# Attention for sixteen images: the loop over pairs of images written out

## The edit

The loop over pairs of images goes; steps -1 to 18 are all written out, with every address and semaphore count a constant. All four engines that call `images` change alike. The steps and their order stay.

```diff
     inside = lambda q: 0 <= q < IMAGES
-    for b in range(-1, 3):
-        step(b, b % 2, inside)
-    with eng.Fori(0, (IMAGES - 6) // 2) as k:
-        step(k * 2 + 3, 1, lambda q: True)
-        step(k * 2 + 4, 0, lambda q: True)
-    for b in range(IMAGES - 3, IMAGES + 3):
+    for b in range(-1, IMAGES + 3):
         step(b, b % 2, inside)
```

## The computation

```python
def _ln_t(v, eps=1e-05):
    m = jnp.mean(v, axis=-1, keepdims=True)
    s = jnp.var(v, axis=-1, keepdims=True)
    return (v - m) / jnp.sqrt(s + eps)

def _L1_attn_ref(inputs):                     # (16, 1024, 128)
    scores = jnp.einsum('bnd,bmd->bnm', inputs, inputs) / jnp.sqrt(d_k)
    weights = jax.nn.softmax(scores, axis=-1)
    return jnp.einsum('bnm,bmd->bnd', weights, inputs)

x = _L0_conv_ref(x, ...)                      # convolutions, gate, batch norm, relu
t = _to_tokens(x)
t = t + _L1_attn_ref(_ln_t(t))                # an image attends to itself alone
t = t + _L1_ffn_ref(_ln_t(t), ...)            # layer norm, router, top 2 of 8 experts
x = _from_tokens(t, x)
```

## Baseline

| | |
|---|---|
| time, median of 3 runs | 1530.06 us (1529.91 to 1533.31) |
| the profiled execution, its time | 1529.91 us |
| the profiled execution, its span | 1528.1 us |
| busy PE / PEld / DVE / ACT / POOL | 91 / 81 / 70 / 60 / 62% of the span |
| chain that ended last | PE 70%, DVE 14%, issue 5%, ACT 4%, DMA 3% |
| instruction queues of the DMA | q8: 47 packets, 0.77 MB; q14: 66 packets, 0.53 MB |
| mean granted TensorE clock | 0.963 |

### Profiler output for the unedited kernel

The page is one execution under the profiler, slowest core; times in us unless marked ns, Lnnn a source line. Parts: engine busy times, 40 slices in busy tenths (PEclk is TensorE's granted clock), DMA queues, the critical chain, the costliest instruction groups (busy, mean ns, idle before and its releaser), DMA issues.

```text
span 1528.1 us, 37516 instructions
## 1 busy us (share of the span) xinstructions
PE 1390.1 (91%) x11392; PEld 1239.6 (81%) x11393; DVE 1074.3 (70%) x3483; ACT 923.8 (60%) x1820; POOL 949.7 (62%) x885
## 2 busy tenths in 40 slices
PE   6998999998896999989999989887899999998893
PEld 5888999996554777767777777887899999998883
DVE  6786777776674687778778847777656566667883
ACT  3557878785665666656565646453455555557774
POOL 4777898984441147667667736777755555665441
PEclk9999999999997999999999979999999999999996
DMA  7540000005740002012111101222222223336655
GB/s 274 219 189 4 0 0 0 0 0 201 254 152 30 2 18 99 32 39 94 52 35 38 41 19 55 69 76 84 85 78 78 78 82 96 91 102 202 225 182 193
DMA packets 76945, 136.27 MB, mean 89 GB/s; under 512 B 13685, under 2 KB 53629, under 8 KB 76705
## 3 DMA queue, kind: packets, MB, share of 16 engines
q1 hardware_dynamic: 57632, 91.93, 18.4%
q0 software_dynamic: 16896, 34.64, 6.6%
q10 hardware_dynamic: 2304, 8.39, 1.4%
HBM read 72.91 MB, written 63.05 MB: 89 GB/s over the span
## 4 chain that ended last, share of the span: by engine, by line
PE 70%; DVE 14%; issue 5%; ACT 4%; DMA 3%; POOL 2%; DVEq 1%; SPq 0%; ACTq 0%; POOLq 0%
PE ps L1841 14%; PE ps L1823 12%; PE ps L1617 7%; PE ps L1724 7%; PE ps L1702 6%; PE ps L1626 4%; PE ps L1674 4%; PE ps L1633 4%; PE ps L1596 3%; PE ps L1604 2%; DVE maps L1268 2%; PE ps L1832 2%; PE ps L1666 2%; DVE maps L1255 2%; PE ps L1765 1%
## 5 line engine op out<-in xcount | busy, mean ns | idle before, releaser
L827 POOL DMA_INDIRECT expert_out<-maps x272 | 281.4, 1034 | 186.7 <-DVE maps L1549 118.1
L793 POOL DMA_INDIRECT routed<-maps x256 | 260.0, 1016 | 142.9 <-issue 74.0
L1841 PE MATMUL ps<-x_sb,maps 128*128 x2176 | 268.9, 277 | 12.5 <-ACT maps L1004 11.7
L1841 PEld LDWEIGHTS ps<-x_sb,maps 128*128 128x128 f32 x2176 | 256.5, 194 | 15.1 <-issue 15.1
L1823 PE MATMUL ps<-in_parts,w_parts 128*128 128x256 f32 x1632 | 231.5, 292 | 20.9 <-DVE in_parts L1542 20.9
L1823 PEld LDWEIGHTS ps<-in_parts,w_parts 128*128 128x128 f32 x1632 | 206.1, 193 | 23.6 <-DVE in_parts L1542 22.3
L1004 ACT ACTIVATE maps<-ps,maps 128x256 f32<-128x256 f32 x544 | 213.9, 483 | 0.5 <-PE ps L1823 0.5
L1702 PE MATMUL ps<-maps 128*128 128x512 f16 x768 | 190.5, 385 | 1.8 <-DVE maps L1263 1.7
L996 ACT CAST in_parts<-ps 128x256 fp32r<-128x256 f32 x136 | 50.6, 372 | 212.8 <-PE ps L1832 211.1
L942 ACT ACTIVATE maps<-ps,small 128x1024 f32<-128x1024 f32 x96 | 106.6, 1111 | 92.0 <-PE ps L1702 92.0
L1617 PE MATMUL ps<-x_sb 128*128 128x128 f32 x1024 | 136.5, 277 | 3.7 <-DVE x_sb L1144 3.7
(11 more groups left out here) (234 smaller groups left out, 2840.1 us busy)
## 6 DMA issues: line engine op xcount, KB each, us to landing
x_sb<-routed SPq DMA_DIRECT2D x136, 136.0 KB
maps<-expert_out SPq DMA_DIRECT2D x16, 1024.0 KB, 6.2
maps<-gate_conv SPq DMA_DIRECT2D x27, 512.0 KB, 3.5
x_sb<-in_x SPq DMA_DIRECT2D x6, 2048.0 KB, 10.0
gate_conv<-maps SPq DMA_DIRECT2D x16, 512.0 KB, 2.7
gate_conv<-x_sb SPq DMA_DIRECT2D x16, 512.0 KB, 2.6
out<-x_sb ACTq DMA_DIRECT2D x16, 512.0 KB, 3.0
expert_out<-maps POOLq DMA_INDIRECT x272
```

The costliest lines, as they stand in the source:

```text
L793: nc.gpsimd.indirect_dma_start(out=routed, out_offset=bass.IndirectOffsetOnAxis(ap=place_u[:, 1 - s, i:i + 1], axis=0), in_=route_rows[:, ...
L827: nc.gpsimd.indirect_dma_start(out=expert_out, out_offset=bass.IndirectOffsetOnAxis(ap=y_to[:, to, a:a + 1], axis=0), in_=y_rows[:, slot, ...
L1841: ins = nc.tensor.matmul(ps[:, 1, (s * SUB + a) * P:(s * SUB + a + 1) * P], hid[:, s, m, a * P:(a + 1) * P], w2[:, ds(e, 1), m * P:(m + 1) ...
```

## Forecast, written ahead of the run

The prediction took TensorE as the attention's busiest engine and the experts' bound, with VectorE's jump pauses on the path. Removing four jumps gave 1530.1 - 16.1 = 1514.0 us, 8 times in 10 between 1510 and 1521 us.

## On the chip

The edit saved 1.3% of the run time.

The kernel now takes 1511.46 us against 1530.88 us for the kernel before in the same comparison; the ratio is 0.987 with a 95% interval of 0.9851 to 0.989. The undisturbed runs lie between 1510.01 and 1511.59 us; one further run, at 4795.81 us, was disturbed and is left out of the ratio; the median of the other three is 1511.34 us. The profiled execution took 1510.01 us, with a span of 1508.1 us.

What follows compares the result with a forecast made beforehand.

Steps and rivals of the forecast that it cites:

- The main cause: At the loop's four jumps back, VectorE stands still, 2.79 us at one, on the path that sets the end.
- The price of the jumps: Attention loop: steps holding the four jumps exceed 28.60 us by 3.40, 3.90, 4.60 and 4.20 us, 16.1 us in all.
- the written-out step: Stretch from 845.00 to 873.60 us, taken as code behind the loop: written-out steps keep the pace of 28.60 us.
- the busiest engine: In the attention TensorE is busiest: its products take 27.58 of 28.60 us in a step without a jump.
- the fetch of the turn's first instructions: At each jump back, VectorE's pause, 2.79 us at one, was read as fetching the next turn's first instructions.
- What carried through: Experts behind the attention: bound by TensorE, they begin when it ends, so the whole 16.1 us should reach the end.
- The other side: Ten steps: code not read ahead beside scatters, about 4 us each, ending near 1554 us; slower by over 0.3%: 0.04.

## Looking back

### Why the prediction was right, and where it fell short

**The main cause was right.** The prediction said that VectorE pauses at each of four jumps back and that this lies on the path that sets the end. It does. VectorE stood still for 2.79, 2.91, 4.01 and 2.73 us at its jumps, and TensorE's transposes waited 10.8 us for the work behind them, 0.0 us after the change. The time fell from 1530.88 to 1511.46 us because VectorE's stream is written out: with VectorE alone written out the kernel took 1512.19 us and the governed part, eleven image steps, 311.0 us, exactly as with all four engines written out (1511.46 and 311.0 us); with VectorE alone in the loop it took 1529.05 us and 330.9 us, as before (330.7 us). The prediction gave the jumps of all engines as one item; TensorE, ScalarE and GpSimd jump within 0.3 us and together contribute nothing.

**The price of the jumps was right to about 1 us.** It was put at 16.1 us, as the excess of four steps over 28.60 us. These steps fell from 32.00, 32.42, 33.26 and 32.82 us to 28.15, 28.49, 28.25 and 28.75 us, 16.9 us together. About 1.8 of that belongs to the shorter written-out step (4 x 0.45 us, below), which leaves 15.1 for the jumps; three of these steps stay longer than the usual 28.16 us without a jump, by 1.0 us together.

**The failed step: the written-out step.** The prediction took the stretch from 845.00 to 873.60 us for code behind the loop, and so 28.60 us for the pace of written-out code. That stretch begins inside the loop's last step, and VectorE leaves the loop only at 859.4 us, so it mixes both forms. VectorE's part of the chain takes 11.95 us in it, against 11.58 written out; 0.23 us of the difference lie before VectorE leaves the loop, its closing branch included, and 0.14 behind. Most written-out steps take 28.1 to 28.2 us. The eleven steps thus give 330.7 - 311.0 = 19.7 us: 16.1 from the jumps, about 11 x 0.45 = 5.0 from shorter steps, less some 1.4 us in four steps of 28.3 to 28.8 us, three of them former jump steps. The longest of these follows a step in which GpSimd's scatters stand in the chain, with a pause of 2.07 us at 755.1 us, and the kernel before has such a pause too (2.16 us at 771.0 us). Why these four steps are longer stays open.

**Why the steps are shorter.** The prediction called TensorE the busiest engine, by its 27.58 busy us of 28.60. The time came out of the other 1.0 us. The chain shows a ring: after the last score product of a step ScalarE takes the exponential, and then the chain stays on VectorE for about 12 us. TensorE has other products meanwhile, runs out of them and waits for VectorE: it is busy for 10.94 of 11.95 us before and 11.01 of 11.58 us after. VectorE's part of that ring in the kernel before, at the addition of the context:
```profile
588.22 0.07 DVEq L1289
588.29 0.05 issue
588.34 0.10 DVE maps L1289
588.43 0.07 issue
588.50 0.07 DVEq L1289
```
Between two additions stands a register instruction of the sequencer (DVEq) that works out the next address. In the written-out form the same work reads:
```profile
614.17 1.35 DVE maps L1284 x5
615.52 0.21 issue
615.73 0.60 DVE maps L1284 x2
```
From the last subtraction of exponentials to TensorE's next product VectorE's part takes 11.95 us before (582.32 to 594.27) and 11.58 us after (580.41 to 591.99). Little of that is won between the additions, which take about 0.27 us each in both forms. About 0.15 us lie in the eight normalisations for the router (2.21 us from 585.86 before, 2.05 us from 611.97 after), 0.14 in the small instructions ahead of them (3.54 and 3.40 us), the rest in smaller pieces. Where VectorE alone keeps the loop its part takes 12.04 us in a step of 28.61 us, so writing out VectorE alone takes 0.46 us off this part and the step. The run in which VectorE made two turns of four steps, with one jump and eight steps on registers, stood 6.7 us above the written-out form in these eleven steps: 3.4 for the jump, some 2.8 for the eight steps and 0.5 in two steps behind the loop. That the register instructions are the cause rests on this run and on the other streams' having no part; which of them delays what was not taken apart.

**What the pause is.** The prediction read it as the fetch of the turn's first instructions. Two things bear this out: a transfer of the instruction queue q14 starts inside each of the four pauses (at 615, 676, 738 and 800 us), and TensorE, whose jumps took 0.2 us with a turn of two steps, paused for 3.1 us in the chain when it alone looped over four steps per turn, with a transfer on its queue q8. The Trainium skill, "Runtime: NRT & Kernel Launch", section "Instruction fetch mechanics", says that a taken branch to a target outside the two pages held forces a fetch before work goes on; the pauses and transfers here agree. The same section of the Trainium skill gives blocks of 16 KiB, and 512 instructions held by most engines, 2,048 by TensorE. TensorE agrees: no pause with about 1,080 records per turn, a pause with twice as many, and 16 KB per packet on q8 (0.77 MB in 47). For VectorE the block differs: q14 moved 8 KB per packet (0.53 MB in 66), and there the measurement decides. VectorE paused with about 330 records per turn, fewer than 512; what it held at the jump no run shows.

**What carried through.** The expert blocks behind the attention took 544.0 us against 543.9 before, so the gain reached the end, less 0.9 us in the steps between. The other side, instructions that cannot be read ahead beside the scatters, did not come: with all streams written out, the stretch from 625 to 855 us loaded 0.38 MB of instructions in place of 0.14 MB, and no step was longer than 28.8 us.

### What to carry to other kernels

Look for each engine's time between the loop's branch and its first instruction of the next turn, and ask whether that engine is on the chain at that moment: here three streams could have stayed in the loop at no cost. Written-out code also takes register instructions out of a chain of short instructions, 0.4 to 0.5 us per step here, and this does not show as one gap. When a stretch is to stand for the form after the change, check on the engine that sets the pace, and not only by the time, that it has left the loop.

### What was not expected of the hardware

Of four engines with the same loop only VectorE paused, 2.73 to 4.01 us, although TensorE's turn has three times as many records; TensorE paused for 3.12 us only when its turn was doubled. In the loop of short turns q8 loaded nothing from 625 to 855 us, while q14 loaded 17 times. A loop of a single turn left the addresses constant, with twelve instructions more than the written-out form, all of them on the loop's own line, and ran its steps at the pace of written-out code, 311.2 us for eleven.
